# The router product placed ahead of the per-batch output-weight products in TensorE's order

**Trace summary.** One profiled execution on the slowest core, in us unless ns is written; L12 is line 12 of the kernel. 1 busy time (PEld: TensorE's weight loads), 2 busy tenths in 40 slices (PEclk: granted clock), 3 DMA queues, 4 the chain that ended last, 5 costly groups with the idle time before them and its releaser, 6 DMA issues.

```text
span 3044.8 us, 40905 instructions
## 1 busy us (share of the span) xinstructions
PE 2981.5 (98%) x14451; PEld 2428.2 (80%) x14451; DVE 2028.3 (67%) x2512; ACT 1237.1 (41%) x1906; POOL 1927.2 (63%) x1342
## 2 busy tenths in 40 slices
PE   8999989999999999899999999999999999999899
PEld 6888768787878787688888888888888888888677
DVE  4332467777777775676767676767676767676785
ACT  4111265555555553434343434343433333333432
POOL 4222465555555555777777777777777777777554
PEclk9999999999999999899999999999999999999999
DMA  7343520212121215322244222254222543222421
GB/s 223 110 132 119 166 79 28 84 42 84 42 84 42 84 35 179 126 104 103 103 152 166 104 103 103 103 157 160 100 106 97 164 152 110 96 110 97 175 91 63
DMA packets 188126, 333.42 MB, mean 110 GB/s; under 512 B 10464, under 2 KB 103136, under 8 KB 185952
## 3 DMA queue, kind: packets, MB, share of 16 engines
q1 hardware_dynamic: 188000, 331.77, 31.5%
HBM read 256.24 MB, written 75.50 MB: 109 GB/s over the span
## 4 chain that ended last, share of the span: by engine, by line
PE 92%; DVE 3%; issue 2%; ACT 1%; POOL 1%; SPq 1%; DMA 1%; DVEq 0%; ACTq 0%; POOLq 0%
PE pair L2130 23%; PE pair L2069 22%; PE pair L313 6%; PE pair L1176 5%; PE pair L299 5%; PE pair L1062 5%; PE pair L1150 4%; PE pair L1133 4%; PE pair L2095 3%; PE pair L2630 3%; PE pair L2110 3%; PE pair L1088 3%; PE pair L1077 2%; PE pair L2104 2%; PE pair L1124 1%
## 5 line engine op out<-in xcount | busy, mean ns | idle before, releaser
L2025 DVE RECIPROCAL g_rsum<-pair 128x512 f32<-128x512 f32 x128 | 429.1, 3353 | 40.3 <-PE pair L2104 40.3
L2069 PE MATMUL pair<-g_xn_hi,g_wq_hi 128*128 128x512 f32 x1024 | 400.1, 391 | 3.2 <-ACT a_x2T_f L761 3.2
L2069 PE MATMUL pair<-g_xn_lo,g_wq_hi 128*128 128x512 f32 x1024 | 399.3, 390 | 0.0
L2069 PE MATMUL pair<-g_xn_hi,g_wq_lo 128*128 128x512 f32 x1024 | 399.1, 390 | 0.0
L2130 PE MATMUL pair<-g_wo_lo,g_at_hi 128*128 128x512 f32 x992 | 386.2, 389 | 0.0
L2130 PE MATMUL pair<-g_wo_hi,g_at_lo 128*128 128x512 f32 x992 | 386.2, 389 | 0.0
L2130 PE MATMUL pair<-g_wo_hi,g_at_hi 128*128 128x512 f32 x992 | 386.0, 389 | 0.0
L2011 DVE SCALAR_TENSOR_TENSOR g_res<-pair,g_tg,g_res 128x512 f32<-128x512 f32 x256 | 191.3, 747 | 258.8 <-PE pair L2130 256.2
L1739 POOL TENSOR_TENSOR g_wq_lo<-g_wq_raw,g_wq_hi 128x1024 fp32r<-128x1024 f32 x129 | 310.1, 2415 | 0.6 <-ACT g_wq_hi L1896 0.6
L1896 ACT ACTIVATE g_q_hi<-g_q_raw 128x512 fp32r<-128x512 f32 x128 | 81.0, 633 | 509.9 <-POOL g_q_raw L1831 509.9
L1831 POOL TENSOR_TENSOR g_q_raw<-g_q_raw,g_rot_b 128x512 f32<-128x512 f32 x128 | 226.6, 1771 | 63.5 <-DVE g_rot_b L1993 63.5
(11 more groups left out here) (256 smaller groups left out, 7070.4 us busy)
## 6 DMA issues: line engine op xcount, KB each, us to landing
g_wq_raw<-in_L_Wq SPq DMA_DIRECT2D x64, 1024.0 KB, 7.2
g_wo_raw<-in_L_Wo SPq DMA_DIRECT2D x62, 1024.0 KB, 6.2
values_split<-c_v SPq DMA_DIRECT2D x64, 256.0 KB, 2.8
keys_split<-c_k SPq DMA_DIRECT2D x32, 512.0 KB, 2.7
xn_turned<-a_x2T SPq DMA_DIRECT2D x16, 1024.0 KB, 7.2
g_k<-keys_split SPq DMA_DIRECT2D x32, 512.0 KB, 3.3
g_v<-values_split SPq DMA_DIRECT2D x32, 512.0 KB, 7.7
c_cx_raw<-in_ctxT SPq DMA_DIRECT2D x16, 512.0 KB, 7.4
```

Source lines behind the costliest of these rows:

```text
L2025: V.reciprocal(rsum[:, :], p_sum[:, :]).then_inc(rsum_done, 1)
L2069: mm = M(bank[:, :], w[a][:, i, cols], x[b][:, i, :], start=(i == 0 and t == 0), stop=(i == KT - 1 and t == 2))
```

**Starting point.**

| what | value |
|---|---|
| time, median of 3 runs | 3045.27 us (3045.12 to 3047.28) |
| the profiled execution: time, span | 3046.75 us, 3044.8 us |
| mean granted TensorE clock | 0.992 |
| busy: TensorE, its weight loads | 98%, 80% of the span |
| busy: VectorE, ScalarE, GpSimd | 67%, 41%, 63% of the span |
| 800 to 1000 us: TensorE, VectorE, ScalarE, GpSimd busy | 199.04, 145.56, 108.79, 106.91 us |
| TensorE's share of the chain that ended last | 92% |

**Computes.**

```python
# attention of layer 0 (per batch, 8 heads of 64)
kh = softmax(kh, axis=-1); qh = softmax(qh, axis=-2) * SCALE
context = einsum('bhdn,bhen->bhde', kh, vh)
out = einsum('bhde,bhdn->bhen', context, qh).reshape(b, HIDDEN, -1)
out = einsum('bcn,oc->bon', out, Wo) + bo
x = x + tanh(g_xattn[0]) * out / norm(out) * g * sqrt(DIM)
...
# feed-forward of layer 0, on the layer norm xf of that x
logits = xf @ Wr.T                       # 8 experts, top 2 of the softmax
h = einsum('ti,eri->ter', xf, A)         # rank 16 of each expert
lora = einsum('ter,te,eor->to', h, w, Bm) * SCALING
x = x + tanh(g_ffn[0]) * (xf @ Wb.T + bias + lora)
```

**Modification.** In a step of TensorE's program the router and low-rank product of batch `s - 1` moves ahead of the output-weight products of batch `s`. The orders of the other engines stay as they are.

```diff
                 x_turn(s - 1, 1)
                 q_project(s + 1, 3)
                 q_turn(s, 7)
+                lora_down(s - 1)
                 w2_make(s)
-                lora_down(s - 1)
                 q_project(s + 1, 4)
                 q_turn(s + 1, 0)
                 n_turn(s - 2, 0)
                 outT(s, 0)
```

**Effect.** The edit hardly moved the run time (+0.4%).

The changed kernel took 3058.05 us (median of 6 runs, 3056.46 to 3059.68) against 3045.19 us for the kernel before (6 runs, 3044.69 to 3047.28): 12.9 us slower. The ratio is 1.004, with a 95% interval of 1.0029 to 1.0051. The profiled execution took 3059.68 us with a span of 3057.8 us and a mean granted clock of 0.991. Between 800 and 1000 us TensorE was busy for 197.54 of 200 us, against 199.04 before.

What follows compares the result with a forecast made beforehand. The prediction took TensorE to bound the first layer. Waits of 7.7 us in fourteen batches and 1.7 to 2 us in the last sum to 9.5 us, taken as 9: 3054 us, range 3050 to 3057.5.

Steps and rivals of the forecast that it cites:

- TensorE sets the pace: First layer, between 800 and 1000 us: TensorE was busy for 199.0 of 200 us, at a granted clock of 1.00.
- The chain's slack of 1.36 us against a delay of 1.87 us: Steady batch: scaling and bias, sent off 1.87 us later, end at about 808.7; TensorE arrives at 808.17, waiting about 0.5 us.
- A wait of 0.55 us a batch with the handover from GpSimd to TensorE: At the output product of fourteen first-layer batches: a new TensorE wait of 0.55 us each, 7.7 us in all.
- The last batch, with 0.2 us of slack: First layer's last batch, without a next batch's projection: 0.2 us of slack against 1.87, a wait of 1.7 to 2 us.
- the router product would not wait in its new place: Ahead of the output-weight products: its input was copied out by 803.27, before TensorE reached the place, so no wait.
- A part paid back out of idle time of TensorE elsewhere: TensorE idles about 0.25 us a batch elsewhere, which may repay part: 9 us taken instead of 9.5.
- The routing result comes 1.1 us earlier and brings nothing: VectorE's next work waits for a residual-stream load, and TensorE's consumer comes some 25 us later: no gain counted.
- The strongest way to no change: Starts of the two swapped products: 5.1 us of weight-load idle hidden, time 3050; chance of within 0.2%: 0.20.

**Why the prediction was right in its mechanism, and where its sizes were off.**

The main cause is a new wait of TensorE. In each batch the output-weight product starts a chain of VectorE's scaling and GpSimd's bias that takes 3.19 us, and the batch's output product reads its end. Before, it ended 1.36 us ahead of that reading; this is its slack. With the router product ahead, the chain starts 1.85 us later, counted from the last query turn ahead of it, and TensorE stands still at the output product until the bias is written. This is shown from two sides. With only half of the router product ahead, the chain was late by 0.93 us, TensorE did not wait in steady batches, and the loss there fell from 0.64 to 0.05 us a batch. With the whole router product ahead but GpSimd's bias cut to a quarter of its columns (0.46 instead of 1.27 us), the loss fell to 0.04 us a batch, and the kernel took 3048.14 us, a ratio of 1.0004 to the kernel before instead of 1.004.

Point by point:

- *TensorE sets the pace, so a stall on it is paid in full.* This held. Between 800 and 1000 us TensorE was busy for 199.04 us before and for 197.54 after. The Trainium skill, page "Perfetto Trace Analysis", section "Optimization Strategy", has the reader look for gaps on the limiting engine and then for the semaphore that each gap waits on; here, in the steady batches, the search gives one new waiter, the output product, and one releaser, the bias.
- *The chain's slack of 1.36 us against a delay of 1.87 us.* This held: the delay was 1.85 us, and TensorE's way from the last query turn to the output product grew from 5.08 us (803.09 to 808.17) to 5.62 us (807.95 to 813.57), so by 0.54 us, against the 0.5 us of the subtraction.
- *A wait of 0.55 us a batch with the handover from GpSimd to TensorE, 14 times, 7.7 us.* The wait was sized well: 0.54 us, of which 0.05 us is the handover (the bias ended at 813.52, the product started at 813.57). Two things were left out. The output product itself went from 7.31 to 7.41 us, which makes 0.64 us in the steady batches. And the first of the fourteen is not like the others: one turn less stands ahead of its output product, its slack was 0.92 us, and it lost 0.98 us. Together the fourteen lost 9.34 us.
- *The last batch, with 0.2 us of slack, 1.7 to 2 us.* Too small: it lost 2.42 us. The step that failed is the statement that the router product would not wait in its new place. It was read off a steady batch, where the next batch's projection stands between the turn of the router's input and the router product. In the last batch that projection is missing, and the router product waited for 0.40 us for ScalarE's copy. So the chain started 2.50 us later and not 1.87, against 0.23 us of slack: 2.02 us for the router product and 0.48 us for its later start. TensorE's way from the last query turn to the output product grew by 2.30 us (3.95 to 6.25); another 0.10 us is the longer output product of the batch before. With the old order put back in the last step alone, that batch added 0.14 us of lag, and the kernel took 3056.46 us.
- *A part paid back out of idle time of TensorE elsewhere, so 9 us instead of 9.5.* This failed. The other wait of TensorE in the steady stretch was 1.3 us between 700 and 1000 us before and 1.4 us after. It hangs on ScalarE's copies of the turned queries in the work behind the output product (at 829.99, in the batch whose output product starts at 808.17 in the kernel before), so it most likely moved along with the stall.
- *The routing result comes 1.1 us earlier and brings nothing.* The second half held: with the early router product kept and the chain shortened, a steady batch was 0.04 us longer than before, not shorter. The first half did not. The router product's copy-out came 1.06 us earlier (2.65 us after the last query turn instead of 3.71), but VectorE started to route 4.13 us after that turn, where it had been 4.03: in its order the scaling of the output weights stands ahead, and that came later.
- *The strongest way to no change: 5.1 us of weight-load idle at the starts of the two products hidden.* It did not come. From the last query turn to the product behind the two, TensorE needed 3.43 us before (803.09 to 806.52) and 3.41 us after (807.95 to 811.36). The idle time of 0.17 us left the router product, whose weight load now began 0.11 us ahead of its first matmul, and came up at the projection behind the two.

Counted from the last query turn ahead of the first product that moved, the lag in the first layer is 11.76 us, where the forecast had 9.5 us and then took 9. Of the 2.3 us missing from 9.5, the fourteen batches make 1.6 and the last one 0.6. The measured time, 3058.05 us, lies 0.55 us above the top of the forecast range, 3057.5 us; the side and the mechanism were right. Of the 13.0 us between the two profiled spans, some 1.4 us come behind the last output product of the first layer. The three other runs have such a rest too (0.5 to 1.3 us), also those whose steady batches do not wait. The runs of one kernel spread by 3 to 4 us. In the kernel before, the granted clock goes with it: of its 23 runs, those with a mean granted clock of 0.993 took 3044.89 us on average, those with 0.991 3047.58 us. The profiled runs compared here had 0.991 (changed) and 0.992 (before). No run here tells what part of that rest the change makes.

**What to carry to other kernels.**

Before an instruction is moved ahead of another on the limiting engine, follow the other's result through the slower engines to the place where the limiting engine reads it, and compare the slack there with the length of what is put ahead. A delay that fits into the slack is almost free (0.93 us of delay against 1.36 us of slack cost 0.05 us a batch), one that is over it is paid for with the excess and a slow start behind it, in every batch. Do the subtraction again for the first and the last turn of the loop, where the work that normally fills the gaps is missing: the first such batch cost 0.98 us and the last one 2.42 us, against 0.64 us for each between them.

**What the runs showed of the hardware that was not expected.**

The product that waited also ran longer. With no wait its group of 64 took 7.31 us, and its weight load began ahead of the first matmul (808.03 against 808.13 with half of the router product ahead). With the wait, weight load and first matmul both began at 813.57, and the group took 7.41 us. The weights are the turned queries, whose last copy had ended at 809.24; the load itself was idle for 0.60 us until GpSimd's write of the other operand, so the wait on that operand held the load back too. The Trainium skill, page "TensorE: Matmul & The Clock Gate", section "Step-by-step: what each phase is for", says that a weight load can be pulled ahead of running matmuls. The trace agrees for the product without a wait (0.10 us ahead), and shows none of it for the product behind the wait, at a price of 0.10 us each time. A wait is not the only thing that goes with it: the output-weight products, for which the trace shows no wait, had weight load and first matmul together at 810.33 as well.
